# Key-value memory layer: 26 of 32 weight tiles split in place of 24, table rounding on ScalarE, and rounding of two tiles in one operation

## The edit

The whole (unsplit) tiles are now tiles 3, 7, 15, 19, 27 and 31, so 26 are split. ScalarE does the table's rounding (`table_high`) that VectorE did, at the same steps. In every group of four tiles, tiles 0 and 1 are rounded by ScalarE in one operation of 128x1024, at the step of tile 1; the remaining split tiles are rounded one by one. Since the split tiles are no longer evenly spaced, the two helpers that prepare the first head's table outside of the stage return a list of stretches of tiles.

```diff
-GROUP, SPLIT = 4, 3
+WHOLE = (3, 7, 15, 19, 27, 31)
...
 def split(jp):
-    return jp % GROUP < SPLIT
+    return jp not in WHOLE
 def splits(upto):
-    return upto // GROUP * SPLIT + min(upto % GROUP, SPLIT)
+    return sum(1 for jp in range(upto) if jp not in WHOLE)
...
         def high_ready(eng, g):
             n, jp = tile_at(g)
...
+            both = 1 if jp % 4 == 0 else 0
+            eng.wait_ge(s["whigh"], n * PER_TURN + splits(jp) + 1 + both)
...
         def _(act):
+            def table_high(hd, q):
+                raw, high, _ = table_parts(hd, q)
+                if q == 0:
+                    act.wait_ge(t["loaded"][hd % 2], 16 * (hd // 2) + 16)
+                    if hd >= 2:
+                        act.wait_ge(s["product"], (hd - 1) * B * JT)
+                A.activation(high, raw, ACT.Copy).then_inc(s["thigh"], 1)
...
-            def high_weights(g):
-                act.wait_ge(s["weight"], g + 1)
-                A.activation(whigh[:, g % RING, :], wt[:, g % RING, :], ACT.Copy).then_inc(s["whigh"], 1)
+            def high_weights(g, tiles):
+                at = slice(g % RING, g % RING + tiles)
+                act.wait_ge(s["weight"], g + tiles)
+                A.activation(whigh[:, at, :], wt[:, at, :], ACT.Copy).then_inc(s["whigh"], tiles)
...
+                    if n // B + 1 < H:
+                        for i, (high_at, _) in enumerate(PART_AT):
+                            if jp == high_at:
+                                table_high(n // B + 1, n % B * PARTS + i)
                     if g + AHEAD - 1 < N * JT:
                         exps(g + AHEAD - 1)
                     if jp == LAG and m >= 0:
                         copy_kv(m)
-                    if split(jp) and jp not in VECTOR_HIGH:
-                        high_weights(g)
+                    if jp % 4 == 1:
+                        high_weights(g - 1, 2)
+                    elif jp % 4 != 0 and split(jp):
+                        high_weights(g, 1)
...
         def _(e):
-            def table_high(hd, q):
...
-                V.tensor_copy(high, raw).then_inc(s["thigh"], 1)
...
-                        for i, (high_at, low_at) in enumerate(PART_AT):
-                            if jp == high_at:
-                                table_high(n // B + 1, n % B * PARTS + i)
+                        for i, (_, low_at) in enumerate(PART_AT):
                             if jp == low_at:
                                 table_low(n // B + 1, n % B * PARTS + i)
```

More of the change, by code:

```diff
@@ L82, in half_table @@
 def half_table(mem, i):
[L84 to L87, removed]
+    found, first = [], i * JT // 2
+    for end in [jp for jp in WHOLE if i * JT // 2 <= jp < (i + 1) * JT // 2]:
+        at = slice(splits(first), splits(end))
+        found.append((mem["table"][:, 0, first:end], mem["thigh"][:, 0, at], mem["tlow"][:, 0, at]))
+        first = end + 1
+    return found
 def measure(nc, k, ch, g, to):
@@ L331, in _ @@
             act.wait_ge(mem["loaded"][0], 16)
-            raw, high, _ = first_table(0)
-            A.activation(high, raw, ACT.Copy).then_inc(thigh, 1)
+            for raw, high, _ in first_table(0):
+                A.activation(high, raw, ACT.Copy).then_inc(thigh, 1)
             act.wait_ge(inw_ready, 1)
@@ L427, in _ @@
             ch.add(G.tensor_tensor(ssm["sin"][:], outer2[:, 0], outer2[:, 1], ALU.add))
-            raw, high, low = first_table(0)
-            pool.wait_ge(thigh, 1)
-            ch.add(G.tensor_tensor(low, raw, high.bitcast(F32), ALU.subtract))
+            for i, (raw, high, low) in enumerate(first_table(0)):
+                pool.wait_ge(thigh, i + 1)
+                ch.add(G.tensor_tensor(low, raw, high.bitcast(F32), ALU.subtract))
         @block.vector
@@ L662, in _ @@
                 nc.scalar.activation(mem["wqhigh"][rows], ssm["wq"][:], ACT.Copy).then_inc(highs, 1)
-            raw, high, _ = half_table(mem, 1)
-            nc.scalar.activation(high, raw, ACT.Copy).then_inc(highs, 1)
+            for raw, high, _ in half_table(mem, 1):
+                nc.scalar.activation(high, raw, ACT.Copy).then_inc(highs, 1)
             for g in range(B):
@@ L685, in _ @@
             mem = k["mem"]
-            raw, high, low = half_table(mem, 1)
-            pool.wait_ge(highs, 5)
+            pool.wait_ge(highs, 4 + len(half_table(mem, 1)))
             for low, raw, high in ((mem["keylow"][0:D], ssm["keyw"][:], mem["keyhigh"][0:D]),
-                                   (mem["wqlow"][0:D], ssm["wq"][:], mem["wqhigh"][0:D]), (low, raw, high)):
+                                   (mem["wqlow"][0:D], ssm["wq"][:], mem["wqhigh"][0:D]),
+                                   *((low, raw, high) for raw, high, low in half_table(mem, 1))):
                 ch.add(nc.gpsimd.tensor_tensor(low, raw, high.bitcast(F32), ALU.subtract))
@@ L770, in memory_turns @@
     SCORES_AT = 28
-    VECTOR_HIGH = ()
     ATT = [dict(sim=9 + 4 * it, peak=10 + 4 * it, exp=12 + 4 * it, turn=13 + 4 * it, copy=14 + 4 * it, out=15 + 4 * it,
@@ L815, in memory_turns @@
             "xturned", "xhigh", "xlow", "zpieces", "zinv", "finals", "pool", "scores", "sscopy", "ranked", "cands", "offsets",
-            "tops", "zexp", "abready", "abturned", "hi", "lo", "pieces", "zready", "exp", "weight", "whigh", "vhigh", "wlow", "thigh",
+            "tops", "zexp", "abready", "abturned", "hi", "lo", "pieces", "zready", "exp", "weight", "whigh", "wlow", "thigh",
             "tlow", "product", "kvcopy", "qready", "qcopy", "zrow", "zrcopy", "zbcast", "kready", "vproj", "vready",
@@ L1379, in weights @@
                                        ALU.mult).then_inc(s["weight"], 1)
-            def high_weights(g):
-                e.wait_ge(s["weight"], g + 1)
-                V.tensor_copy(whigh[:, g % RING, :], wt[:, g % RING, :]).then_inc(s["vhigh"], 1)
             def scale_keys(m):
@@ L1458, in _ @@
                         weights(n * JT + jp + 1)
-                    if jp in VECTOR_HIGH:
-                        high_weights(n * JT + jp)
             scale_keys(N - 1)
```

## The program it belongs to

```python
scores, idx = jax.lax.top_k(sim, PK_TOPK)                 # two halves of 64 keys
score = scores[0][..., :, None] + scores[1][..., None, :] # 16 x 16 pairs
final_scores, pk_idx = jax.lax.top_k(score, FINAL_TOPK)
final_scores = softmax(final_scores)
k = einsum('bnhk,bnhkd->bnhd', kv_scores, keys_table[ind])
v = einsum('bnhk,bnhkd->bnhd', kv_scores, values_table[ind])
...                                                       # causal attention of q, k, v; @ Wo
```

## Where the time went without the edit

| what | value |
|---|---|
| median of 3 runs | 853.14 us (843.76 to 855.22) |
| profiled execution, its own time | 843.67 us |
| its span, slowest core | 841.9 us |
| spans of the 8 cores | 834.7 to 841.9 us |
| PE busy | 765.5 us (91%) |
| DVE busy | 715.3 us (85%) |
| ACT busy | 651.6 us (77%) |
| POOL busy | 613.0 us (73%) |

### Its profile

How to read it: one execution, slowest core, us unless ns; L and a number is a source line. 1 busy time by engine, 2 the same in 40 slices (tenths; PEclk the granted TensorE clock), 3 DMA queues, 4 the chain that set the end, 5 groups by cost and what they waited for, 6 DMA issues and landing times. The chain is left out here.

```text
span 841.9 us, 14326 instructions; the slowest of 8 cores (834.7 to 841.9 us)
## 1 busy us (share of the span) xinstructions
PE 765.5 (91%) x4140; PEld 530.1 (63%) x4140; DVE 715.3 (85%) x2026; ACT 651.6 (77%) x1312; POOL 613.0 (73%) x700
## 2 busy tenths in 40 slices
PE   0479878999999999999999999999999999998886
PEld 0463645676767576767676666767676767676565
DVE  4678758999999999999999999999999998665546
ACT  3122268999999899999999999998899999984541
POOL 2524449988888878888989898989788888872510
PEclk9875869999999999999999999999999999999989
DMA  5800000002000200020002000100200000000000
GB/s 147 244 1 0 2 0 1 1 1 100 2 1 1 101 2 1 2 100 1 2 0 101 2 1 25 77 2 1 91 11 0 2 1 1 2 1 1 1 2 13
DMA packets 5803, 21.96 MB, mean 26 GB/s; under 512 B 2922, under 2 KB 3755, under 8 KB 4702
## 3 DMA queue, kind: packets, MB, share of 16 engines
q1 hardware_dynamic: 5726, 21.05, 7.6%
HBM read 20.79 MB, written 0.26 MB: 25 GB/s over the span
## 5 line engine op out<-in xcount | busy, mean ns | idle before, releaser
L916 POOL TENSOR_TENSOR k_wlow<-k_w,k_whigh 128x512 fp32r<-128x512 f32 x384 | 494.5, 1310 | 87.9 <-ACT k_whigh L1189 87.8
L1378 DVE SCALAR_TENSOR_TENSOR k_w<-bank,k_ew 128x512 f32<-128x512 f32 x512 | 346.0, 680 | 22.9 <-PE bank L998 14.1
L1185 ACT ACTIVATE k_ew<-bank 128x512 f32<-128x512 f32 x512 | 298.3, 596 | 10.2 <-PE bank L969 7.8
L1189 ACT ACTIVATE k_whigh<-k_w 128x512 fp32r<-128x512 f32 x384 | 242.6, 632 | 43.5 <-DVE k_w L1378 41.0
L990 PE MATMUL bank<-k_whigh,k_thigh 128*128 128x512 f32 x384 | 215.7, 562 | 3.9 <-ACT k_kvs L1201 3.6
L969 PE MATMUL bank<-k_pieces,k_sel 128*128 128x512 f16 x512 | 198.1, 388 | 9.7 <-DVE k_w L1378 8.6
L998 PE MATMUL bank<-k_wlow,k_thigh 128*128 128x512 f32 x384 | 155.0, 404 | 0.2 <-POOL k_wlow L916 0.2
L995 PE MATMUL bank<-k_whigh,k_tlow 128*128 128x512 f32 x384 | 154.2, 402 | 0.0
L993 PE MATMUL bank<-k_w,k_table 128*128 128x512 f32 x256 | 133.3, 602 | 0.0
L969 PEld LDWEIGHTS bank<-k_pieces,k_sel 128*128 128x128 f16 x512 | 53.9, 106 | 94.3 <-issue 47.4
L990 PEld LDWEIGHTS bank<-k_whigh,k_thigh 128*128 128x128 f32 x384 | 74.7, 195 | 26.6 <-issue 16.6
(11 more groups left out here) (290 smaller groups left out, 1113.5 us busy)
## 6 DMA issues: line engine op xcount, KB each, us to landing
k_table<-in_table SPq DMA_DIRECT2D x8, 2048.0 KB, 8.6
ids<-in_id SPq DMA_DIRECT2D x2, 512.0 KB
ids<-in_id SPq DMA_DIRECT2D x3, 256.0 KB
k_sel<-in_pair_sel SPq DMA_DIRECT2D x1, 512.0 KB
out<-h SPq DMA_DIRECT2D x2, 128.0 KB, 2.0
tab<-in_tables_t SPq DMA_DIRECT2D x1, 194.0 KB
e_w<-in_w SPq DMA_DIRECT2D x1, 130.0 KB
bx<-in_ssm_b SPq DMA_DIRECT2D x1, 128.0 KB, 3.1
```

The source lines that it names most:

```text
L916: G.tensor_tensor(wlow[:, r, :], wt[:, r, :], whigh[:, r, :].bitcast(F32), ALU.subtract).then_inc(s["wlow"], 1)
L1185: A.activation(ew[:, g % 4, :], Z[g % 4][:], ACT.Exp).then_inc(s["exp"], 1)
L1189: A.activation(whigh[:, g % RING, :], wt[:, g % RING, :], ACT.Copy).then_inc(s["whigh"], 1)
L1378: V.scalar_tensor_tensor(wt[:, g % RING, :], Z[g % 4][:], -SHIFT, ew[:, g % 4, :], ALU.is_ge, ALU.mult).then_inc(s["weight"], 1)
```

## Expected

TensorE was taken to bound the turn; 0.4 us of its work and some waits on weights cut it from 40.3 to about 39.7 us. Sixteen turns give 9 to 10 us: 844 against 853.1 us, 8 in 10 between 830 and 858.

## Measured

The edit cost 1.8% of the run time.

| | before | after |
|---|---|---|
| median | 848.45 us (4 runs, 843.40 to 855.22) | 859.16 us (4 runs, 856.74 to 861.16) |
| span of the profiled execution, slowest core | 841.9 us | 858.2 us |
| spans of its 8 cores | 834.7 to 841.9 us | 849.2 to 858.2 us |

The changed kernel is slower: ratio 1.0182, 95% interval 1.0156 to 1.0209, so that it isn't decided whether by more than 2%. With the experiments the kernel before was run 26 more times on two chips (medians 843.63 and 844.16 us, none above 846.11), so that its usual time is nearer to 844 than to the 853.1 us of the first table.

The account below looks back on a forecast made before the run.

Parts of the forecast that it names:

- TensorE bounds the turn, so its saving counts: Table stage: TensorE, busy 39.7 of 40.3 us, sets the turn; two fewer whole tiles save about 0.4 us a turn.
- VectorE loses 3.6 us a turn, and little of it is gained: Table stage: without four table casts VectorE falls from 38.5 to 34.9 us a turn; the turn doesn't gain those 3.6 us.
- ScalarE rises to 38.5 us and so becomes as full as VectorE was: Table stage: casts add 2.1 us, two roundings 1.3, pairs give back 1.9; ScalarE goes from 37.0 to 38.5 us a turn.
- GpSimd has 37.3 us, which is less than the turn of 39.7: Table stage: two more low halves add 2.6 us to GpSimd's 34.7, giving 37.3 us a turn.
- The strongest way to the other side: Late pair rounding, seven split tiles in a row, ScalarE's burst: turn 1.2 us longer, 872 us; slower by over 2%: 0.14.

Follow-up runs that it names:

- run 26: Not a label: the unchanged kernel before was run 26 more times on two chips, medians 843.63 and 844.16 us.

## Review

### Why the prediction was wrong

The forecast was 844 us, 1% faster than the 853.1 us then on the table; the kernel took 859.2 us, and is 1.8% slower than the kernel before. (That kernel's usual time is 844 us, so what the forecast says is 9 to 10 us less, and what came is 15.5 us more.)

The step that failed: the forecast took TensorE's saving of 0.4 us a turn as the turn's saving, and put what waits for GpSimd's queue at nothing, since GpSimd's sum of 37.3 us fitted into the turn.

The main cause: GpSimd's queue in the middle of the turn. GpSimd does the large subtractions for the low halves (1.3 us each) and, in program order between them, two small jobs that the next turn's ranking needs: the candidate sums (behind tile 8) and the offsets (behind tile 18). Before the change the queue came to tile 8 at 10.7 us of the turn, after it at 12.0: with only tiles 8 and 9 rounded singly again 0.7 us of this comes back, with all tiles 1.1. Splitting tile 11 puts one more subtraction in, and from tile 9 to the offsets the queue has no gap to catch up in. The candidate sums come later, VectorE stands still for them (0.9 us a turn, nothing before), and the weights of tile 13 start 1.1 us later. The offsets come 2.2 us later; VectorE stands still for them too (1.3 us a turn, 0.2 before), and the weights of tile 22 start at 28.0 in place of 25.8 us. The rest of the turn makes up 1.3 us of it, and sixteen turns are 0.96 us longer each.

Four runs bear on it. With nothing but the offsets moved two tiles ahead in GpSimd's queue, no engine having less work, the wait for them vanishes and the turn falls by 0.56 of the 0.96 us (the kernel's time, ratio 1.016, doesn't show it, as one core lost 12 us behind the stage at a lower clock). With only the pair of tiles 8 and 9 undone half of the loss is gone (1.0094), and of VectorE's two waits it is the one for the candidate sums that goes. With 24 split tiles in place of 26 the loss is gone (ratio 0.9993), and with single roundings in place of pairs it is gone too (0.9993); but these two change more than the queue ahead of the offsets.

Point by point:

- *TensorE bounds the turn, so its saving counts.* This step failed. A split tile is indeed cheaper for TensorE: 0.18 us less at tile 3, against the 0.2 us that were predicted. But the changed kernel left TensorE busy for 243.0 of 250 us, where it was 246.4, and with 26 split tiles and single roundings it had the same saving and the time was that of the kernel before (0.9993), while VectorE waited 0.7 us a turn for the offsets in place of 0.2. A busy share of 98.5%, with ends that are modelled, did not make TensorE's saving the turn's. In the kernel before, too, the weights of tile 22 started 1.33 us after GpSimd ended the low half of tile 18, as in all traces but the one with the offsets moved. So the tie to GpSimd's offsets was there already, with 0.2 us of wait to show for it; whether it set the turn of the kernel before wasn't tested.
- *VectorE loses 3.6 us a turn, and little of it is gained.* The size held (34.5 us of work a turn after, 34.9 forecast). Of the gain nothing came: with the table's rounding given back to VectorE, and the rest of the change kept, the kernel was 0.4% faster (ratio 1.014 against 1.0182, median turn 41.1 against 41.3 us). Nor is it VectorE's relief that makes the end of the turn shorter than before: behind tile 22 the turn took 14.6 us before, 13.4 after, and 12.9 with VectorE rounding the table again. With 24 split tiles, where the table's move and the pairs stand alone, the rest of the turn became 1.7 us shorter, and the weights of tile 22 came 1.6 us later.
- *ScalarE rises to 38.5 us and so becomes as full as VectorE was.* It rose to 38.8 us (234.7 of 250 us at 41.3 us a turn), but as a limit it was the lesser one. With single roundings it worked 241.9 of 250 us in a faster kernel. With the table's rounding taken off it again, only 0.4% came back (1.014), all of it behind tile 22.
- *GpSimd has 37.3 us, which is less than the turn of 39.7.* The sum was right (223.5 of 250 us, 37.0 us a turn), and as a sum it fitted. What didn't fit was the stretch from tile 8 to tile 18, with 10 subtractions, the candidate sums and the offsets, which VectorE waits for. An average over the turn hides that.
- *The strongest way to the other side* named the late first tile of a pair and the run of split tiles beside the candidate sums, at 1.2 us a turn and 872 us. It was nearly what happened (0.96 us a turn), except that it named neither wait of VectorE, and it was left out of the sum.

The Trainium skill says in "PSUM — Partial Sum Buffer", section "Engine vs sequencer instructions", that the queues of ScalarE, VectorE and GpSimd are strict FIFO. The trace agrees: GpSimd's offsets started 0.1 us after the ninth low half ended, and moved ahead in program order they ran before two of them.

What stays open: after the offsets were moved, 0.4 us a turn remain. One part may be the wait for the candidate sums, which that run left at 0.9 us a turn: the weights of tiles 13 to 21 stayed late, so did TensorE's product of tile 17, and the weights of tile 23 waited for its buffer. Another may be ScalarE's crowded steps behind tile 22, where tile 23's rounding was added: with 24 split tiles, tile 23 being whole, the rest of the turn takes 0.4 us less, and with the table rounded by VectorE 0.5 us. Neither was run together with the moved offsets, so both are argued and not shown.

### What to carry to other kernels

Where engines work in program order, look for the small operation that another engine waits for behind a run of large ones, and count the large ones between its inputs and its place. The engine's share over the whole turn says nothing about it. A batched operation delays the first of its items by the wait for the last; that is free where the consumer has slack, and costs where the consumer's queue is about to run without gaps. Two parts that cost nothing without each other can cost together: here undoing either the two more split tiles or the pairs gave back everything. And a wait that a profile shows isn't yet what it costs: with 24 split tiles VectorE still stood 1.0 us a turn for the offsets, and the kernel was as fast as before.

### What the runs showed of the hardware

VectorE and GpSimd block each other on operations with two inputs in SBUF. In the kernel before, VectorE's subtraction of 128x384 took 0.55 us in one place and 1.24 us in another, both at the same work:

```profile
412.47 2.84 POOL L916 TENSOR_TENSOR k_wlow<-k_w,k_whigh 128x512 fp32r<-128x512 f32 x2
...
413.62 0.55 DVE L1297 TENSOR_TENSOR k_tlow<-k_table,k_thigh 128x384 fp32r<-128x384 f32 x1
```

```profile
428.83 1.28 POOL L916 TENSOR_TENSOR k_wlow<-k_w,k_whigh 128x512 fp32r<-128x512 f32 x1 [1.25 <-ACT k_whigh L1189]
...
429.29 1.24 DVE L1297 TENSOR_TENSOR k_tlow<-k_table,k_thigh 128x384 fp32r<-128x384 f32 x1
```

The second began inside a GpSimd subtraction, which ended at 430.11 us, and itself ended 0.42 us later. The first began just before GpSimd's next one, which then took about 1.6 us: the pair of GpSimd operations is 2.84 us long in place of 2 x 1.28. The Trainium skill has this in "SBUF — State Buffer", section "SBUF: two separate sides": the two share a pair of ports under an exclusive lock, and whoever starts first keeps it for the whole instruction; by that rule, the traces agree in both directions. VectorE's casts of the table spread in the same way: between 350 and 600 us of the kernel before, single ones of 128x384 took from 0.35 to 1.27 us, 0.99 on average, so that much of it was probably waiting; in the kernel that put them back on VectorE beside pairs they took 0.61 us on average.

TensorE's granted clock in the last 50 us can part two cores that run the same program: 0.61 on one and 1.00 on the other over the same 20 us, after 0.83 on both with TensorE busy 15.7 and 16.1 of 20 us. The two spans are 857.8 and 843.1 us. A change in a stage of 650 us was better judged by its median turn, the same on all cores to within about 0.1 us, than by the slowest core.
